# A decoder layer on one core: eight fetch buffers, the residual added in the expert slots, blanks written a tile ahead, another order of a pair's keys

## The diff under test

The fetched rows of the expert stage get eight buffers in place of six, and a fetch waits only for the slot that used its buffer to be done. x2 is no longer kept on the chip for all tiles: each of a position's two slot results has the row's x2 added, in the instruction that applies the weight, so that the sum of the two rows is twice what the layer norm needs; the weight is no longer halved and the norm's epsilon is multiplied by four. The last stage takes two matmuls of a tile's rows in place of three. The counts for the blanks are taken one tile earlier, each blank is twice as long, all are issued by SyncE's queue, and the last tile's scatter waits for them. The output tiles have four buffers in place of six. A pair's keys are read head first and parity second; v is written in that order by two DMAs, one for the even and one for the odd positions.

```diff
...
+NX = 8
 NB = 6
 NF = 4
+NO = 4
...
-        dv = nc.dram_tensor("dv", (B, P, D), F32).ap()
+        dv = nc.dram_tensor("dv", (B, P // 2, H, 2, HD), F32).ap()
...
-        x2_all = sb("x2_all", [P, B, D])
...
-            row = engine.value_load(rest[0:1, e:e + 1], min_val=0, max_val=(E - 1) * REGION * P + B * P)
-            engine.dma_start(xs.rearrange("n p d -> (n p) d")[bass.ds(row, P)], blank[:, e]).then_inc(rest_kept, 16)
+            row = engine.value_load(rest[0:1, e:e + 1], min_val=0, max_val=(E - 1) * REGION * P + (B - 1) * P)
+            engine.dma_start(xs.rearrange("n p d -> (n p) d")[bass.ds(row, 2 * P)].rearrange("(r p) d -> p r d", p=P),
+                             blank[:, e].unsqueeze(1).to_broadcast([P, 2, DW])).then_inc(rest_kept, 16)
...
-                if tE is not None:
-                    sp.wait_ge(x2_done, tE + 1)
-                    sp.dma_start(x2_all[:, bass.ds(tE, 1)].rearrange("p o d -> p (o d)"), x2
-                                 ).then_inc(x2_kept, 16)
...
-                    sp.wait_ge(v_kept, 16 * tO + 16)
+                    sp.wait_ge(v_kept, 32 * tO + 32)
                     if tQ is not None:
                         sp.wait_ge(avs_done, tQ + 1)
-                    pairs = one(dv, tO).rearrange("o (n g a) (h d) -> g (o a h) n d", g=NJ, a=2, d=HD)
+                    pairs = one(dv, tO).rearrange("o (n g) h a d -> g (o h a) n d", g=NJ)
...
-            for e in range(0, E, 2):
+            for e in range(E):
                 clear_rest(sp, e)
             sp.wait_ge(n_slots, 1)
-            sp.wait_ge(rest_kept, 16 * E)
...
-                b = s % NB
-                if s >= NB:
-                    sp.wait_ge(xgT_done, s - NB + 1)
-                    sp.wait_ge(y_out, s - NB + 1)
+                b = s % NX
+                if s >= NX:
+                    sp.wait_ge(y_out, s - NX + 1)
...
-                                               k_blk[:, :, :, 2 * s:2 * s + 2].rearrange("p g t a -> p g a t"),
+                                               k_blk[:, :, :, 2 * s:2 * s + 2],
...
+                    if isinstance(tE, int) and tE == B - 2:
+                        for k in range(TOP):
+                            nc.tensor.matmul(S2[:, E:2 * E], ones_b[:], seen[:, k], start=(k == 0),
+                                             stop=(k == TOP - 1))
...
-            pe.wait_ge(x2_kept, 16 * B)
             for t in range(B):
                 b, n = t % NF, t % NB
-                pe.wait_ge(xg_loaded[n], 16 * (len(range(n, SLOTS, NB)) + t // NB) + 16)
+                pe.wait_ge(xg_loaded[n], 16 * (len(range(n, SLOTS, NX)) + t // NB) + 16)
                 if t >= NF:
                     pe.wait_ge(o_done, t - NF + 1)
-                nc.tensor.matmul(sum_banks[b][:, 0:D], ident[:], x2_all[:, t], start=True, stop=False)
                 for k in range(TOP):
-                    ins = nc.tensor.matmul(sum_banks[b][:, 0:D], ident[:], yy[n][:, k], start=False,
+                    ins = nc.tensor.matmul(sum_banks[b][:, 0:D], ident[:], yy[n][:, k], start=(k == 0),
...
-                        act.wait_ge(v_kept, 16 * tP)
+                        act.wait_ge(v_kept, 32 * tP)
                     copy(vs[:], Y[:, 0:D]).then_inc(v_out, 1)
                     act.wait_ge(v_out, tP + 1)
-                    act.dma_start(one(dv, tP).rearrange("o p d -> (o p) d"), vs[:]).then_inc(v_kept, 16)
+                    for a in range(2):
+                        act.dma_start(one(dv, tP)[:, :, :, a].rearrange("o q h d -> (o q) h d"),
+                                      vs[a:P:2].rearrange("q (h d) -> q h d", d=HD)).then_inc(v_kept, 16)
...
-            act.wait_ge(n_step, 1)
-            act.wait_ge(c_spare, 1)
-            for e in range(1, E, 2):
-                clear_rest(act, e)
-
...
-                b, n = t % 2, t % NB
+                b, n = t % 2, t % NO
                 act.wait_ge(off_done, t + 1)
-                if t >= NB:
-                    act.wait_ge(stored[n], 16 * (t // NB))
+                if t >= NO:
+                    act.wait_ge(stored[n], 16 * (t // NO))
...
-                    nc.gpsimd.tensor_scalar(den[:], second[:], 1.0, 2.0, ALU.add, ALU.mult).then_inc(w_step, 1)
+                    nc.gpsimd.tensor_scalar(den[:], second[:], 1.0, None, ALU.add).then_inc(w_step, 1)
...
+                    if isinstance(tE, int) and tE == B - 1:
+                        pool.wait_ge(rest_kept, 16 * E)
...
+                    if isinstance(tE, int) and tE == B - 2:
+                        nc.vector.tensor_tensor(rest[:], S2[0:1, E:2 * E], base_f[0:1], ALU.add).then_inc(n_step, 1)
...
-            nc.vector.tensor_tensor(rest[:], S3[0:1, 0:E], base_f[0:1], ALU.add).then_inc(n_step, 1)
...
-                dve.wait_ge(xg_loaded[s % NB], 16 * (s // NB) + 16)
+                dve.wait_ge(xg_loaded[s % NX], 16 * (s // NX) + 16)
                 if s >= NB:
                     dve.wait_ge(y_kept[s % NB], 16 * (s // NB))
-                nc.vector.tensor_copy(to[s % NB][:], xg[s % NB][:, D:D + 1].bitcast(I32)).then_inc(to_done, 1)
+                nc.vector.tensor_copy(to[s % NB][:], xg[s % NX][:, D:D + 1].bitcast(I32)).then_inc(to_done, 1)
...
-                nc.vector.tensor_scalar(yg[s % NB][:], y_banks[b][:, 0:D], xg[s % NB][:, D + 1:DW], None, ALU.mult
-                                        ).then_inc(y_out, 1)
+                g = xg[s % NX]
+                nc.vector.scalar_tensor_tensor(yg[s % NB][:], y_banks[b][:, 0:D], g[:, D + 1:DW], g[:, 0:D],
+                                               ALU.mult, ALU.add).then_inc(y_out, 1)
...
-                nc.vector.tensor_scalar(ve3[b][:], mv3[b][:, 1:2], EPS, None, ALU.add).then_inc(ln3_step, 1)
+                nc.vector.tensor_scalar(ve3[b][:], mv3[b][:, 1:2], TOP ** 2 * EPS, None, ALU.add).then_inc(ln3_step, 1)
 
             def shift(t):
                 b = t % 2

...
```

More of the change, by code:

```diff
@@ L187, in decoder_layer @@
         rest = sb("rest", [1, E], I32)
-        xg = [sb(f"xg{i}", [P, DW]) for i in range(NB)]
+        xg = [sb(f"xg{i}", [P, DW]) for i in range(NX)]
         xgT = [sb(f"xgT{i}", [P, KC, P]) for i in range(2)]
@@ L202, in decoder_layer @@
         rstd3 = [sb(f"rstd3{i}", [P, 1]) for i in range(2)]
-        o_sb = [sb(f"o_sb{i}", [P, D]) for i in range(NB)]
+        o_sb = [sb(f"o_sb{i}", [P, D]) for i in range(NO)]
         T = bank("T")
@@ L219, in decoder_layer @@
         xT_loaded, ctxT_loaded, x_loaded = (sem(n) for n in ("xT_loaded", "ctxT_loaded", "x_loaded"))
-        qk_kept, v_kept, a_kept, x2_kept, spare_kept = (sem(n) for n in (
-            "qk_kept", "v_kept", "a_kept", "x2_kept", "spare_kept"))
+        qk_kept, v_kept, a_kept, spare_kept = (sem(n) for n in (
+            "qk_kept", "v_kept", "a_kept", "spare_kept"))
         q_loaded, k_loaded, v_loaded, attn_loaded, q_paired = (sem(n) for n in (
@@ L224, in decoder_layer @@
         sorted_x = sems("sorted_x", TOP)
-        xg_loaded, y_kept = sems("xg_loaded", NB), sems("y_kept", NB)
-        stored = sems("stored", NB)
+        xg_loaded, y_kept = sems("xg_loaded", NX), sems("y_kept", NB)
+        stored = sems("stored", NO)
         c_fill, c_ident, c_iota, c_ones, c_before, c_seen, c_spare, c_U = (
@@ L401, in _ @@
                 sp.dma_start(yy[t % NB][:], pair[t]).then_inc(xg_loaded[t % NB], 16)
-            for b in range(NB):
-                sp.wait_ge(stored[b], 16 * len(range(b, B, NB)))
+            for b in range(NO):
+                sp.wait_ge(stored[b], 16 * len(range(b, B, NO)))
         @block.tensor
@@ L649, in slot_x @@
                 b = s % 2
-                pe.wait_ge(xg_loaded[s % NB], 16 * (s // NB) + 16)
+                pe.wait_ge(xg_loaded[s % NX], 16 * (s // NX) + 16)
                 if s >= 2:
@@ L653, in slot_x @@
                 for c in range(KC):
-                    ins = nc.tensor.transpose(xgT_banks[b][:, P * c:P * c + P], xg[s % NB][:, P * c:P * c + P], ident[:])
+                    ins = nc.tensor.transpose(xgT_banks[b][:, P * c:P * c + P], xg[s % NX][:, P * c:P * c + P], ident[:])
                 ins.then_inc(xgT_done, 1)
@@ L1094, in step @@
                         dve.wait_ge(x2T_done, tD)
-                        dve.wait_ge(x2_kept, 16 * tD)
                         dve.wait_ge(x2_paired, tD)
```

## The computation

```python
# first sublayer, B=16, S=128, H=16 heads of HD=16
q, k = apply_rope(q, inv_freq), apply_rope(k, inv_freq)
scores = einsum('bshd,bstd->bsht', q, k) / sqrt(HD)       # among the heads of one position
attn = einsum('bsht,bstd->bshd', softmax(scores), v)
x = layernorm(x + attn.reshape(b, s, 256) @ wo.T)
# second sublayer
x = layernorm(x + cross_attention(x, ctx, mask, ...))      # this x is called x2 in the kernel
# third sublayer, E=8, K=2, F=128
w, idx = top_k(softmax(x @ router_w), 2);  w = w / w.sum(-1)
act = silu(x @ gate_proj[e]) * (x @ up_proj[e])
x = layernorm(x + sum over the two e of w[e] * (act @ down_proj[e]))
```

## Where the time went without the edit

| what | value |
|---|---|
| median of 3 runs | 440.59 us (438.55 to 441.5) |
| profiled execution | 439.92 us, span of its trace 438.0 us |
| busy TensorE / VectorE / ScalarE / GpSimd | 351.6 / 230.8 / 195.7 / 145.8 us |
| granted TensorE clock, mean of the span | 0.935 of full speed |
| DMA packets | 145,759, of which 107,232 under 512 B; 54.13 MB |
| share of the 16 DMA engines, queue 1 (SyncE's) | 38.3% for 128,688 packets |
| score matmuls (L439), 128x128 moving, 512 of them | 34.3 us busy in all, mean of one 417 ns |
| weighted sums of cross-attention (L419), 128x128 moving, 512 of them | 25.9 us busy in all, mean of one 285 ns |
| last scatter of x2 rows, issue on GpSimd | 308.60 to 309.56 us |
| median from issue to landing of such a scatter | 3.6 us |
| list of slots written (L1187) | 308.83 to 309.24 us |
| one step of the pipeline (x2 written at 147.36 and at 163.43 us) | 16.07 us |
| data rate in the slice 416 to 427 us | 281 GB/s |

### One profiled run, no edit

One profiled execution on the slowest core, in us unless ns is written; L12 is line 12 of the kernel. 1 busy time (PEld: TensorE's weight loads), 2 busy tenths in 40 slices (PEclk: granted clock), 3 DMA queues, 4 the chain that ended last, 5 costly groups with the idle time before them and its releaser, 6 DMA issues.

```text
span 438.0 us, 11435 instructions
## 1 busy us (share of the span) xinstructions
PE 351.6 (80%) x3383; PEld 278.4 (64%) x3383; DVE 230.8 (53%) x803; ACT 195.7 (45%) x489; POOL 145.8 (33%) x237
## 2 busy tenths in 40 slices
PE   3367799999999999999999886963098888894893
PEld 3355488787687687778778765632076666673682
DVE  4023356656656755765765766454134454543373
ACT  1123565664565565555555555430044444442142
POOL 7001022342342343243243335233114444444142
PEclk9889999999999999999999999865579999998698
DMA  7446554655666676675775343011434454442782
GB/s 229 109 92 117 102 90 89 139 117 138 174 130 136 167 135 137 163 149 122 170 154 87 97 96 74 13 38 36 135 84 123 121 144 124 128 130 81 224 281 72
DMA packets 145759, 54.13 MB, mean 124 GB/s; under 512 B 107232, under 2 KB 140512, under 8 KB 145728
## 3 DMA queue, kind: packets, MB, share of 16 engines
q1 hardware_dynamic: 128688, 35.49, 38.3%
q10 hardware_dynamic: 13632, 8.92, 6.4%
q0 software_dynamic: 3408, 9.34, 6.0%
HBM read 29.68 MB, written 21.94 MB: 118 GB/s over the span
## 4 chain that ended last, share of the span: by engine, by line
PE 36%; issue 19%; DVE 13%; DMA 12%; POOL 9%; SPq 5%; ACT 3%; DVEq 1%; POOLq 0%; ACTq 0%
DMA xg<-xs 6%; PE W L459 4%; PE K L482 4%; POOL xs L926 4%; PE K L485 3%; PE U L419 3%; POOL rstd L900 2%; PE U L664 2%; PE W L664 2%; PE K L426 2%; PE Y L439 2%; DVE ex L978 2%; POOL rstdx L900 2%; DMA dqk<-qks 2%; PE S L495 2%
## 5 line engine op out<-in xcount | busy, mean ns | idle before, releaser
L900 POOL TENSOR_TENSOR rstd<-ve,neg_half 128x1 f32<-128x1 f32 x48 | 30.0, 624 | 143.3 <-DVE ve L1012 117.8
L958 POOL DMA_INDIRECT yd<-yg,to x39 | 37.4, 959 | 55.7 <-DVE to L1194 54.5
L426 PE MATMUL K<-xT_in,wqkv_sb 128*128 128x128 f32 x256 | 38.1, 294 | 8.8 <-DMA wqkv_sb<-wqkv_dram 6.7
L426 PEld LDWEIGHTS K<-xT_in,wqkv_sb 128*128 128x128 f32 x256 | 33.0, 200 | 13.8 <-issue 10.9
L926 POOL DMA_INDIRECT xs<-x_pair,place x32 | 32.2, 1005 | 27.5 <-DVE place L1064 20.2
L439 PE MATMUL Y<-k_blk,q_pairs 128*32 128x128 f32 x512 | 34.3, 417 | 8.0 <-DMA k_blk<-dqk 5.9
L419 PE MATMUL U<-ex,v 128*17 128x128 f32 x512 | 25.9, 285 | 12.3 <-DVE ex L978 12.1
L978 DVE TENSOR_SCALAR ex<-ex,ex_top 128x512 f32<-128x512 f32 x64 | 29.3, 480 | 5.4 <-ACT ex L726 5.4
L439 PEld LDWEIGHTS Y<-k_blk,q_pairs 128*32 128x32 f32 x512 | 21.6, 126 | 15.1 <-ACT q_pairs L714 6.4
L1067 DVE BATCH_NORM_STATS2 stx<-X 128x6 f32<-128x256 f32 x16 | 6.9, 433 | 43.1 <-PE X L575 43.1
L419 PEld LDWEIGHTS U<-ex,v 128*17 128x17 f32 x512 | 13.9, 101 | 21.3 <-DVE ex L978 12.5
(11 more groups left out here) (203 smaller groups left out, 876.2 us busy)
## 6 DMA issues: line engine op xcount, KB each, us to landing
xg<-xs SPq DMA_DIRECT2D x39, 129.0 KB, 2.3
dqk<-qks ACTq DMA_DIRECT2D x16, 256.0 KB, 3.9
yy<-yd SPq DMA_DIRECT2D x16, 256.0 KB, 3.7
xT_in<-xT_dram SPq DMA_DIRECT2D x16, 128.0 KB, 2.1
x_in<-x_dram SPq DMA_DIRECT2D x16, 128.0 KB, 2.3
ctxT_in<-ctxT_dram SPq DMA_DIRECT2D x16, 128.0 KB
dv<-vs ACTq DMA_DIRECT2D x16, 128.0 KB, 3.0
q_heads<-dqk SPq DMA_DIRECT2D x64, 32.0 KB, 2.0
```

The costliest lines, as they stand in the source:

```text
L426: ins = nc.tensor.matmul(K[:, P * m:P * m + P], wqkv_sb[:, c, P * m:P * m + P], xT_in[:, c], start=(c == 0), stop=(c == KC - 1))
L900: return nc.gpsimd.tensor_tensor(o, i, neg_half[:], ALU.pow)
L958: nc.gpsimd.indirect_dma_start(out=yd.rearrange("n p d -> (n p) d"), out_offset=bass.IndirectOffsetOnAxis(ap=to[b][:], axis=0), in_=yg[b][ ...
```

## Forecast, written ahead of the run

The prediction took the loop through VectorE, TensorE, scatters and GpSimd to bound the tile pipeline, and TensorE the expert stage with eight buffers. It summed 440.6 - 2 - 7 - 4 = 427.6 us and predicted 427.5 us, range 419 to 436 us.

## Timing with the edit

Faster: a run takes 5.3% less time than it did.

The changed kernel takes 416.77 us (median of 4 runs, 415.34 to 418.45) against 440.32 us for the kernel before in the same comparison: a ratio of 0.947, with a 95% interval of 0.9415 to 0.9524. The profiled execution took 417.87 us, with a span of 416.1 us.

What follows compares the result with a forecast made beforehand.

Steps and rivals of the forecast that it cites:

- The expert stage: Fetch loop: six buffers cover three slots, near 2.0 us a slot; eight cover five, 1.2 us, TensorE the limit; saves 7 us.
- Between the stages: Between tile pipeline and expert stage: blanks done a tile ahead, the last scatter decides, landing at 312 to 313 us; saves about 2 us.
- The sum: Last stage without x2: 6.9 us would go if TensorE stayed the limit; data rate and VectorE reduce this to 4 us.
- The pipeline of tiles: Steps of 16.07 us held by the loop through VectorE's clip, TensorE, scatters and GpSimd's powers; cheaper score matmuls save 0 us.
- The way to a slower kernel: Tile pipeline: v's small packets arrive late, holding TensorE 1.7 us in some 13 steps; 22 us more, about 450 us.

## Review

### Why the direction was right and the size was not

The main cause of the 23.5 us between 440.3 and 416.8 us is the pair of added fetch buffers. Put alone into the kernel before, eight fetch buffers (with four output buffers) took it from 441.6 to 422.8 us and its expert stage, timed from the fetch of its second slot to the first read of its results, from 87.8 to 72.0 us, which is 15.8 of the 23.5 us; taken back to six in the changed kernel, they cost 16.9 us and made the stage 86.4 us long.

**The expert stage: right mechanism, a term sized at less than half.** The prediction said that six buffers hold the stage to one round of fetch, transpose, gate and up, result and next fetch for three slots, that eight would let TensorE be the limit, and that this is worth 7 us. The first two parts hold, and 15.8 us were saved. The buffer count gives the curve: stages of 117.4, 86.4, 74.7 and 72.0 us with five, six, seven and eight buffers. Most rounds take 5.6 to 6.0 us, longer ones hold a slow fetch for the most part, so five and six buffers allow a slot each 2.85 and 1.93 us; TensorE needs 1.625 us. Seven buffers would reach TensorE's limit if every fetch took its 2.3 us; their stage was 2.7 us longer than with eight, and its chain of waits holds fetches of 4.00 and 2.96 us; with eight, no fetch stands in the chain of waits after the first.

The step that failed is the pricing of this term by TensorE's waits for fetched rows, 16.4 us less 8.7 us for the first. Those waits are only the idle half of what late fetches cost. TensorE's idle time in the stage fell by 8.0 us, near the forecast, but its busy time fell by 7.8 us too, from 73.7 to 65.9 us, for the same 351 matmuls at the same granted clock of 0.95. That the buffers do this is shown: with nothing changed but five, six, seven or eight of them, these matmuls were busy for 79.3, 73.3, 67.4 and 65.9 us. Added up group by group (transposes, gate and up, down, transposes of the hidden tile), the busy times are 94.9 us before and 91.0 us after; so half of the 7.8 us is in groups that are recorded as longer, and the other half is neighbouring groups that overlap less.

How a late fetch gets into busy time can be followed in part. In the chain of waits of the kernel before, the two transposes behind a late fetch stand with 0.44 us, and pairs of down matmuls with 0.47 to 0.68 us; in undisturbed slots of the kernel after these are 0.22 and 0.43 us. One such pair of the kernel before:

```profile
390.34 0.67 PE S L682 x2
```

The weight loads of the down matmuls also stood idle with no releaser named ("issue"). In the kernel before:

```profile
PEld S L682 <- issue: 9.0, 27, 0.8
```

In the kernel after, which has it in 2 slots in place of 27:

```profile
PEld S L682 <- issue: 1.5, 2, 0.8
```

With seven, six and five buffers this row counts 6, 26 and 33 slots, so it goes with the late fetches. That TensorE's queue loses its lead in a stall, and then shows the loading of a slot's expert number that stands between the two groups of matmuls, is an argument from the program's order; no run took that instruction away. The Trainium skill says in "Perfetto Trace Analysis", section "Tensor Engine Instruction (MATMUL, LD_WEIGHTS)", that the profiler estimates the end of a TensorE instruction and that weight loads can be pulled ahead of running matmuls. No run here shows how an end is set, so the split into idle and busy time is no firmer than that estimate; the length of the stage does not rest on it. With the second the trace agrees: in the kernel before, the weight loads of a down pair start at 375.26 us, while the gate and up matmuls ahead of it are recorded until 375.64 us.

The trace of the kernel before came nearer by another way: a round of 5.9 us for three slots is 1.97 us a slot, and a slot's own matmuls in it are, where they are shortest in the chain of waits, 0.22 + 0.87 + 0.47 us and 0.11 us for the hidden tile's transpose, 1.67 us. The difference over 38 slots is 11 us, and 13 us with the down pair at the 0.43 us of the trace after. The prediction formed the first number and never set it against the second. The rest up to 15.8 us was not taken apart; rounds with slow fetches are in it, as one of 7.3 us whose fetch took 3.77 us.

**Between the stages: right.** The prediction counted on the last scatter in place of the blanks, and on about 2 us. The scatter was issued by 310.4 us and landed 2.5 us after its start, and the expert stage began 3.1 us earlier as counted from the last tile's router matmuls. What the prediction did not see is that two parts of the change need each other here: with the stores of x2 put back, the blanks stand behind the last of them on SyncE's queue, the last tile's scatters wait 8.7 us for them, and the stage begins at 322.0 in place of 314.0 us.

**The sum: right size, with a limit that was left out.** Leaving the third matmul out was put at 4 us of a possible 6.9, with the data rate and VectorE as the limits. The sum became 3.7 us shorter, and with the third matmul back it was 33.96 us long again. The chain of waits after runs through two stores of output tiles, 4.31 and 3.70 us long, of whose buffers the change has four in place of six; ScalarE stood waiting for stores five times, 3.5 us in all. The prediction put nothing in for these buffers. The data rate that it named is there as well: from 395 to 405 us, where the two stores lie, the share of the DMA engines was 0.97 and 1.01. Six output buffers with two matmuls were not tried, so how much each of the two limits held back stays open, and the near hit on the size is in part luck.

**The pipeline of tiles: right.** The forecast was 0 us for the new order of keys, though it makes the score matmuls cheaper. They were busy for 20.9 us in place of 34.3, and the step nearly kept its length (15.96 us against 16.07), since the loop through VectorE's clip, TensorE, the scatters and GpSimd's powers holds it; TensorE's wait for the clip grew from 12.1 to 15.0 us, and that for ScalarE's exponentials before the scores from 0.8 to 3.4 us. With the old order and v's single write put back the kernel took 417.6 us, the same, with steps of 15.95 us; with the stores of x2 put back a step took 16.06 us, so the 0.1 us goes with those. The way to a slower kernel that was named, v arriving late, did not happen: packets under 512 B rose from 107,232 to 140,000 without a longer step.

### What to carry to other kernels

Price a starved stage by its two rates: the round trip of a buffer divided by the slots that it covers, against the busiest engine's own time per slot in an undisturbed stretch. The waits that the profile names were only half of the loss here, since in the starved kernel the same matmuls were also recorded as longer and overlapped less. A buffer more than the usual fetch time asks for paid for the slow fetches (2.7 us of the stage between seven and eight, from one trace of each), and work that was moved ahead in a program must also stand ahead of every wait on the queue that issues it.

### What the runs showed of the hardware

Reading the moving keys as pairs of neighbours (8 bytes together, then a step of 128 bytes) in place of single values 128 bytes apart made one 128x128 score matmul 306 ns in place of 417 ns in the mean, with the same data and count; with the old order put back it was 417 ns again. The prediction took these matmuls to become cheaper and gave no size. The Trainium skill says in "SBUF — State Buffer", section "Door 1: The DMA port swizzle", that reads keep full bandwidth only with at least two hits in each 16-byte line; this case agrees in that one value a line kept the 512 matmuls busy for 34.3 us (33.9 us with the old order put back) and two values a line for 20.9 us; whether two already give the full bandwidth no run shows.
